# The residual of two blocks of a graph network summed by identity products in TensorE's banks

**Trace summary.** One profiled execution on the slowest core, in us unless ns is written; L12 is line 12 of the kernel. 1 busy time (PEld: TensorE's weight loads), 2 busy tenths in 40 slices (PEclk: granted clock), 3 DMA queues, 4 the chain that ended last, 5 costly groups with the idle time before them and its releaser, 6 DMA issues.

```text
span 248.4 us, 3543 instructions
## 1 busy us (share of the span) xinstructions
PE 234.0 (94%) x1297; PEld 187.6 (76%) x1306; DVE 203.2 (82%) x415; ACT 137.9 (56%) x209; POOL 35.6 (14%) x34
## 2 busy tenths in 40 slices
PE   7998999997999999999999899998999999999990
PEld 3577997797969996895797768965575478999870
DVE  0988997869985998799999789979987579879674
ACT  4177686766983798427393643883265433762200
POOL 4000000650065006500000000000000000083000
PEclk9999999999999999999999999999999999999998
DMA  7999999995996399999909936045064004800001
GB/s 254 402 333 366 360 417 417 355 349 164 382 364 247 135 364 379 423 419 377 424 29 347 412 109 274 3 157 202 1 255 129 0 0 152 357 0 4 0 0 63
DMA packets 12609, 58.53 MB, mean 236 GB/s; under 512 B 2663, under 2 KB 3114, under 8 KB 12458
## 3 DMA queue, kind: packets, MB, share of 16 engines
q1 hardware_dynamic: 12562, 58.30, 61.1%
q10 hardware_dynamic: 30, 0.00, 0.0%
HBM read 57.83 MB, written 0.47 MB: 235 GB/s over the span
## 4 chain that ended last, share of the span: by engine, by line
PE 55%; DVE 24%; DMA 6%; issue 6%; ACT 5%; POOL 2%; SPq 1%; DVEq 0%; POOLq 0%
PE bank L479 10%; DVE lows L1357 8%; PE bank L517 5%; PE bank L519 5%; DMA ring<-in_stream 4%; PE bank L521 4%; PE bank L657 4%; PE bank L655 4%; PE bank L667 4%; DVE stats L1369 3%; PE bank L920 3%; DVE norm L1385 2%; ACT highs L1028 2%; DMA region<-in_rows 2%; POOL rstd L422 2%
## 5 line engine op out<-in xcount | busy, mean ns | idle before, releaser
L1357 DVE TENSOR_TENSOR lows<-ring,highs 128x1536 fp32r<-128x1536 f32 x24 | 48.7, 2062 | 1.4 <-ACT highs L1028 1.1
L1028 ACT CAST highs<-ring 128x1536 fp32r<-128x1536 f32 x30 | 42.9, 1482 | 4.3 <-DMA ring<-in_stream 4.3
L655 PE MATMUL bank<-highs,act_parts 128*128 128x384 f32 x96 | 33.0, 344 | 1.7 <-DVE lows L1357 1.7
L422 POOL TENSOR_TENSOR rstd<-mv,mhalf 128x1 f32<-128x1 f32 x9 | 5.0, 551 | 198.0 <-DVE mv L1376 198.0
L657 PE MATMUL bank<-lows,act_parts 128*128 128x384 f32 x96 | 32.3, 336 | 0.0
L479 PE MATMUL bank<-ring,actT 128*128 128x384 f32 x72 | 25.0, 495 | 0.0
L452 PE MATMUL bank<-warm 128*128 128x512 bf16 x84 | 22.7, 406 | 2.1 <-POOL warm L403 1.3
L428 POOL TENSOR_TENSOR lows<-ring,highs 128x1536 fp32r<-128x1536 f32 x6 | 20.8, 3472 | 10.7 <-DVE act_parts L1475 5.7
L667 PE MATMUL bank<-highs,act_parts 128*128 128x384 f32 x108 | 20.5, 339 | 0.0
L479 PEld LDWEIGHTS bank<-ring,actT 128*128 128x128 f32 x72 | 13.5, 194 | 9.1 <-issue 1.3
L655 PEld LDWEIGHTS bank<-highs,act_parts 128*128 128x128 f32 x96 | 18.1, 188 | 2.4 <-DVE lows L1357 2.4
(11 more groups left out here) (261 smaller groups left out, 483.8 us busy)
## 6 DMA issues: line engine op xcount, KB each, us to landing
ring<-in_stream SPq DMA_DIRECT2D x65, 768.0 KB, 7.1
ring<-in_edge SPq DMA_DIRECT2D x2, 768.0 KB, 8.6
region<-in_att SPq DMA_DIRECT2D x1, 1024.0 KB, 4.6
att_c<-in_att SPq DMA_DIRECT2D x1, 768.0 KB, 9.3
pair<-in_att SPq DMA_DIRECT2D x1, 768.0 KB, 8.6
region<-in_att SPq DMA_DIRECT2D x1, 768.0 KB, 6.3
ring<-in_edge SPq DMA_DIRECT2D x1, 640.0 KB, 11.9
x<-in_x SPq DMA_DIRECT2D x1, 384.0 KB, 3.2
```

The lines of the kernel that those rows point to most:

```text
L655: pe.matmul(bank_[:, 0:HALF], high, highs_r[:, b:b + HALF], start=opens and k == 0, stop=True, skip_group_check=True)
L1028: act.copy(highs_r[:, u], ring[:, u]).then_inc(sem("weight_high"), 1)
L1357: v.tensor_tensor(lows_r[:, u], ring[:, u], highs_r[:, u].bitcast(F32), ALU.subtract).then_inc(sem("weight_low"), 1)
```

**Timings so far.**

- time, median of 3 runs: 250.39 us (249.89 to 251.12)
- the profiled execution: 250.19 us, span 248.4 us, mean granted TensorE clock 0.995
- TensorE products busy: 234.0 us, 94% of the span
- VectorE busy: 203.2 us, 82%
- ScalarE busy: 137.9 us, 56%
- chain that ended last: TensorE 55%, VectorE 24%, DMA 6%, issue 6%, ScalarE 5%

**Task.**

```python
# end of block 0 (L0): nodes come from three message-passing layers
qkv = nodes @ Wqkv.T + bqkv
scores = jnp.einsum('nhd,mhd->hnm', q, k)      # 8 heads of 96
probs = jax.nn.softmax(scores, axis=-1)
attn = jnp.einsum('hnm,mhd->nhd', probs, v).reshape(n, D)
attended = attn @ Wo.T + bo
return nodes + attended

# block 2 (L2): two convolutions, one head
h = gat_conv(x, src, dst, W1, att_src1, att_dst1, b1, n)
h = jax.nn.relu(h)
out = gat_conv(h, src, dst, W2, att_src2, att_dst2, b2, n)   # ends in  alpha @ (h @ W2) + bias

x = _layernorm(x + L0(x, ...), axis=-1)
x = _layernorm(x + L1(x, ...), axis=-1)
x = _layernorm(x + L2(x, ...), axis=-1)
x = _layernorm(x + L3(x, ...), axis=-1)
```

**Change tried.** For the output projection x is no longer added by VectorE: TensorE adds it into the bank as a product of the identity with x, in front of the projection and together with its bias. The same is done for the second half of the second convolution, whose bias rows move ahead of the first convolution. The block's statistics and its normalisation then read the bank where x was summed in it. Banks A[2:4] and G change places in the output projection, A[0:2] and A[2:4] in the second convolution, and the numbers of filling products change. The bf16 copy of the identity and the first mask are made behind the attended heads instead of in front of them.

```diff
--- before.py
+++ after.py
@@ -461,6 +461,11 @@
                 return pe.matmul(dst[:, 0:n], ones3[b:b + 3, :], row3[b:b + 3, bass.ds(at + off, n)],
                                  start=start, stop=stop, skip_group_check=open_group)
 
+            def add_residual(bank_, half):
+
+                return pe.matmul(bank_[:, 0:HALF], ident[:, :], x[:, half * HALF:(half + 1) * HALF],
+                                 start=False, stop=False)
+
             def first_rows(banks, name, at, w, stop=False):
 
                 for half in range(2):
@@ -761,15 +766,17 @@
                                    start=True, stop=True)
                 mm.then_inc(sem("scores"), 1)
             pe.wait_ge(sem("v_nat"), 2)
+            pe.wait_ge(sem("x_sum"), 1)
             for b in range(2):
-                keep_warm(G[0], 2 * W_PROB if b == 0 else W_PROB // 2)
+                if b == 0:
+                    keep_warm(A[0], W_PROB - 1)
+                add_row(G[b], "bo", b * HALF, HALF, start=True, stop=False)
+                add_residual(G[b], b)
                 pe.wait_ge(sem("prob"), b + 1)
                 for h in range(4 * b, 4 * b + 4):
                     mm = pe.transpose(T[b][:, (h % 4) * P:(h % 4 + 1) * P], prob[:, h, :], ident[:, :])
                 mm.then_inc(sem("probT_psum"), 1)
-                if b == 0:
-                    pe.wait_ge(sem("score_shift"), 2)
-                    first_rows(A[2:4], "bo", 0, HALF)
+            pe.wait_ge(sem("score_shift"), 2)
             for b in range(2):
                 pe.wait_ge(sem("probT"), b + 1)
                 for h in range(4 * b, 4 * b + 4):
@@ -780,24 +787,30 @@
                 pe.wait_ge(sem("attended"), half + 1)
                 for c in range(HC):
                     cc = half * HC + c
-                    mm = pe.transpose(G[half][:, c * P:(c + 1) * P], norm[:, cc * P:(cc + 1) * P], ident[:, :])
+                    mm = pe.transpose(A[2 + half][:, c * P:(c + 1) * P], norm[:, cc * P:(cc + 1) * P],
+                                      ident[:, :])
                 mm.then_inc(sem("attnT_psum"), 1)
-            late_project(U_WO, A[2:4], (hid_high, hid_low), "out_proj", ready=
+            late_project(U_WO, G, (hid_high, hid_low), "out_proj", ready=
                          lambda which, k: pe.wait_ge(sem("attnT_" + which), k // HC + 1) if k % HC == 0 else None)
 
 
             def x_transposes(n):
-                banks, filled = (G, A[2]) if n == 2 else (T, A[0] if n == 1 else G[0])
+                banks = G if n == 2 else T
                 if n == 2:
                     first_rows(T, "g1b", 0, 512, stop=True)
-                keep_warm(filled, W_BLOCK + (2, 5, 0)[n])
+                keep_warm(A[0], W_BLOCK + (0, 5, -3)[n])
                 for half in range(2):
                     pe.wait_ge(sem("x_ready"), 2 * n + half + 1)
                     for c in range(HC):
                         cc = half * HC + c
                         mm = pe.transpose(banks[half][:, c * P:(c + 1) * P], x[:, cc * P:(cc + 1) * P], ident[:, :])
                     mm.then_inc(sem("actT_psum"), 1)
-                keep_warm(filled, W_COPY)
+                if n == 1:
+                    for half in range(2):
+                        add_row(A[2 + half], "c2b", half * HALF, HALF, start=True, stop=False)
+                    add_residual(A[3], 1)
+                else:
+                    keep_warm(A[0], W_COPY)
 
             x_transposes(0)
             pe.wait_ge(sem("actT"), 6)
@@ -902,12 +915,11 @@
             def c1_out(k):
                 pe.wait_ge(sem("c1_outT_a" if k < HC else "c1_outT_b"), k % HC + 1)
             terms(hidT, "c2", c1_out)
-            convolve(U_C2, A[2:4], hidT, "c2")
+            convolve(U_C2, A[0:2], hidT, "c2")
             for half in range(2):
                 pe.wait_ge(sem("conv_h"), CONV_H["c2"] + half + 1)
-                pe.matmul(A[half][:, 0:HALF], alphaT4[:, 0, :], h_nat[:, half * HALF:(half + 1) * HALF],
-                          start=True, stop=False)
-                add_row(A[half], "c2b", half * HALF, HALF).then_inc(sem("c2_agg"), 1)
+                pe.matmul(A[2 + half][:, 0:HALF], alphaT4[:, 0, :], h_nat[:, half * HALF:(half + 1) * HALF],
+                          start=False, stop=True).then_inc(sem("c2_agg"), 1)
 
             def residual(cs):
 
@@ -1156,7 +1168,7 @@
             act.copy(probT[:, 0:4, :].rearrange("p h n -> p (h n)"), T[0][:, :]).then_inc(sem("probT"), 1)
             act.wait_ge(sem("probT_psum"), 2)
             act.copy(probT[:, 4:8, :].rearrange("p h n -> p (h n)"), T[1][:, :]).then_inc(sem("probT"), 1)
-            high_copies(0, G, hid_high, "attnT_psum", "attnT_high")
+            high_copies(0, A[2:4], hid_high, "attnT_psum", "attnT_high")
 
             for i, w in enumerate((w_l, w_r)):
                 for q in range(2):
@@ -1259,12 +1271,12 @@
                                bias=cols[:, COL_C1B + c:COL_C1B + c + 1]).then_inc(sem("c1_outT_a"), 1)
             late_high(U_G1 + 3)
             late_high(U_R2 + 1)
-            copy_h(A[2:4], HALF, 0, "c2")
+            copy_h(A[0:2], HALF, 0, "c2")
             raw_logits(1, "c2")
             exponentials(1, "c2")
             late_high(U_R2 + 2)
             copy_alphaT(1, "c2")
-            copy_h(A[2:4], HALF, 1, "c2")
+            copy_h(A[0:2], HALF, 1, "c2")
             late_high(U_R2 + 3)
 
             high_copies(2 * LAYERS + 8, G, act_high, "actT_psum", "act_high")
@@ -1520,7 +1532,8 @@
             low_copies(2 * LAYERS, T, act_high, act_low, "act_high", "act_low")
 
             v.wait_ge(sem("nodes"), 2 * LAYERS + 2)
-            step(v.tensor_tensor(x[:, :], x[:, :], nodes[:, :], ALU.add))
+            v.tensor_tensor(x[:, :], x[:, :], nodes[:, :], ALU.add).then_inc(sem("x_sum"), 1)
+            v.wait_ge(sem("x_sum"), 1)
 
             v.wait_ge(sem("actT_psum"), 2 * LAYERS + 4)
 
@@ -1559,14 +1572,12 @@
                 step(v.tensor_reduce(small[:, 24 + 4 * b:28 + 4 * b], prob[:, 4 * b:4 * b + 4, :], AX.X, ALU.add))
             step(v.reciprocal(small[:, 32:40], small[:, 24:32]))
             late_low(U_WO + 2)
-            v.tensor_copy(identb[:, :], ident[:, :]).then_inc(sem("identb"), 1)
 
             def edge_mask(m, edges):
 
                 v.tensor_scalar(m[:, :, :], edges.unsqueeze(1).broadcast_to([P, 4, P]), 0.5, MASKED,
                                 ALU.is_lt, ALU.mult).then_inc(sem("masks"), 1)
 
-            edge_mask(mask1, cnt)
             for b in range(2):
                 v.wait_ge(sem("attn_psum"), b + 1)
                 v.tensor_tensor(norm[:, b * HALF:(b + 1) * HALF].rearrange("p (h n) -> p h n", h=4),
@@ -1574,21 +1585,27 @@
                                 small[:, 32 + 4 * b:36 + 4 * b].unsqueeze(2).broadcast_to([P, 4, DH]),
                                 ALU.mult).then_inc(sem("attended"), 1)
 
-            def block_end(banks, name, n, weighed_between=()):
+            def block_end(banks, name, n, summed, weighed_between=()):
 
                 for half in range(2):
                     v.wait_ge(sem(name), half + 1)
                     s = slice(half * HALF, (half + 1) * HALF)
-                    step(v.tensor_tensor(x[:, s], banks[half][:, 0:HALF], x[:, s], ALU.add))
-                    half_stats(half, x[:, s], D)
+                    if half in summed:
+                        half_stats(half, banks[half][:, 0:HALF], D)
+                    else:
+                        step(v.tensor_tensor(x[:, s], banks[half][:, 0:HALF], x[:, s], ALU.add))
+                        half_stats(half, x[:, s], D)
                     if half == 0 and weighed_between:
                         weigh("c2", U_C2, weighed_between)
                 row_stats(n)
                 for half in range(2):
                     s = slice(half * HALF, (half + 1) * HALF)
-                    normalise(x[:, s], x[:, s]).then_inc(sem("x_ready"), 1)
-
-            low_copies(0, G, hid_high, hid_low, "attnT_high", "attnT_low")
+                    normalise(x[:, s], banks[half][:, 0:HALF] if half in summed else x[:, s]
+                              ).then_inc(sem("x_ready"), 1)
+
+            v.tensor_copy(identb[:, :], ident[:, :]).then_inc(sem("identb"), 1)
+            edge_mask(mask1, cnt)
+            low_copies(0, A[2:4], hid_high, hid_low, "attnT_high", "attnT_low")
             v.wait_ge(sem("blk_in"), 16)
             v.wait_ge(sem("bd_zero"), 1)
             for i in range(2):
@@ -1596,7 +1613,7 @@
                     v.tensor_copy(bd[q * O1:(q + 1) * O1, i * P + q * O1:i * P + (q + 1) * O1],
                                   blk[q * O1:(q + 1) * O1, i * O1:(i + 1) * O1]).then_inc(sem("bd"), 1)
             weigh("c2", U_C2, range(1))
-            block_end(A[2:4], "out_proj", LAYERS, range(1, 3))
+            block_end(G, "out_proj", LAYERS, range(2), range(1, 3))
             v.wait_ge(sem("x_ready"), 2)
             weigh("c2", U_C2, range(3, 7))
 
@@ -1724,7 +1741,7 @@
```

(2 more changed lines are left out.)

**Forecast.** The prediction took a chain of dependent waits through VectorE, TensorE and ScalarE as the bound, TensorE alone from 169.91 to 193.8 us. Terms -1.2, +0.45 and -0.83 sum to -1.6 us, from 250.39 to 248.8 us, range 247.9 to 250.0.

**Outcome.** Change in run time: -0.58%.

The changed kernel took 248.44 us (median of 8 runs) against 250.14 us for the kernel before in the same runs: a ratio of 0.9942, 95% interval 0.9914 to 0.997. Timed again in five rounds it took 249.48 us against 249.87 us, ratio 0.9981 (0.9951 to 1.0012). The two traces, cut into stages, say what lies behind both figures.

The account below looks back on a forecast made before the run.

Parts of the forecast that it names:

- The mask and the identity copy ahead of the attended heads: Output projection: 0.14 and 0.33 us on the chain move behind the attended heads, into VectorE's wait for copies: -0.47 us.
- The statistics of the projection's second half: Output projection: VectorE alone would gain 1.61 us, but TensorE ends the second half about 145.33 us, leaving 1.4 us.
- From there to block 1: After the projection's statistics: filling products, cut only by two, may eat 0.2 of the 1.4 us, leaving -1.2 us.
- The identity products in the softmax: Ahead of the output projection: two identity products replace filling products in the softmax and cost nothing.
- The bias rows and the identity product ahead of the first convolution: Two bias rows of 0.26 us and an identity product of 0.65 replace two fills, on TensorE's chain: +0.45 us.
- The second convolution: Bias row leaves its place behind each aggregation (-0.26 us), the second half's add goes (-0.57 us): -0.83 us.
- The sum of the convolutions' part: Both convolutions together: +0.45 us ahead of the first and -0.83 us at the second.
- The granted clock, the way to a slower kernel: Fewer fills bridge the softmax; half the output projection at half speed costs 2.9 us, giving 251.7 us; slower: chance 0.06.

**Why the prediction held, and what its sum was made of.**

The main cause of the measured gain is the output projection's part: with x added on TensorE and the mask behind the attended heads, the way from the score maximum to block 1 fell from 19.45 to 18.46 us, and with that part alone the three stages that the change touches were 0.99 us shorter. The convolutions' part adds 0.06 us: alone it left the time at a ratio of 0.9999 (0.9973 to 1.0024). The whole change is worth 1.05 us in these stages, in two traces of either kernel to 0.03 us. The first timing showed 1.70 us. The remaining 0.65 us is outside the stages that the change touches, and timed again the kernel was 0.39 us faster; between timings the medians moved from 250.14 to 249.74 and 249.87 us for the kernel before, and from 248.44 to 249.48 us for the changed one. The start, up to the same instruction, took from 129.92 to 133.13 us over eight traces. That the start made the excess fits these numbers; it was not tested by itself. So the forecast of 248.8 us was close to the measured 248.44 us in part by luck: its -1.6 us was 0.55 us too much for what the change does, and the first timing was off the same way. The mechanism held, and the sizes of three terms did not; 1.05 us are 0.42%, a little under the 0.5% that the forecast counted as faster.

- The mask and the identity copy ahead of the attended heads, forecast at -0.47 us: right. They ran in VectorE's wait for the next copies.
- The statistics of the projection's second half, forecast to start 1.4 us sooner and then to be held by TensorE: right. They started 1.39 us sooner (15.86 to 14.47 us after the score maximum), after 0.30 us of waiting for the bank.
- From there to block 1 the prediction took off 0.2 us, for filling products that end late. This is the term that was furthest off: 0.40 us were lost (3.99 us in place of 3.59), and the transposes of the second half waited for the second normalisation, which ended at 147.20 us, 0.3 us after the fills. The normalisations read the bank now, and a normalisation of 384 fp32 columns took 672 ns from the bank and 479 ns from SBUF. In a kernel whose normalisations read x in SBUF again, which leaves the attention's and the convolution's sums out of what follows, and which ran two fills fewer, the 3.59 us came back and the stage was 0.38 us shorter. The fills stood close behind: had the source alone been changed, by an estimate only 0.14 us would have come back. The Trainium skill (VectorE: DVE Perf Modes, "The perf-mode tier table" and under it "Why PSUM operands drop a tier") states that a single-source fp32 operation such as this one runs at double rate out of SBUF and at single rate as soon as an operand lies in PSUM; the trace agrees in the sign, 672 against 479 ns, a ratio of 1.4 and not 2 for the whole instruction.
- The identity products in the softmax, forecast as free: right. They ran in place of fills, and the attended heads came as early as the mask's move alone allows.
- The bias rows and the identity product ahead of the first convolution, forecast at +0.45 us: +0.62. The term was mis-sized. The rows and the product took 1.27 us in place of 1.17 (the product 0.84 on the chain, not 0.65; why it took longer no wait in the trace shows) and began 0.1 us later. With the identity product alone taken away the stage was 19.51 us, as before: the two bias rows are free there, and the product is all of the cost.
- The second convolution, where the bias row leaves the place behind each aggregation and one add goes, forecast at -0.83 us: -0.68. Again it was the normalisation of the second half out of the bank: with SBUF as its source the stage fell by another 0.18 us. Three fills fewer at this block's end belong to the gain; the forecast did not name them.
- The sum of the convolutions' part was forecast at -0.38 us and was -0.06. The identity product there costs 0.62 us on TensorE, which is on the chain, to save 0.43 us behind VectorE. Moving the bias rows alone was better by 0.19 us in these two stages; the whole time of that kernel, 249.05 us, can't show so little.
- The granted clock, the way to a slower kernel: it didn't fall. It was 1.00, the higher level, over each of the three stages in both kernels, though 14 filling products were left out (78 in place of 92, counted by their weight loads).

**What to carry to other kernels.**

An add that moves from VectorE into an accumulating bank is free only where TensorE would idle or fill; where TensorE is the chain, it costs about the product's time, here 0.62 us against 0.43 us saved. When the sum stays in the bank, count what its later readers pay: the operation that disappears (0.57 us) and the slower read of the next one (0.19 us) belong in the same sum. A change of 0.4% is read from stages between fixed instructions, which repeated to 0.03 us between two traces of the same kernel here (0.11 us was the most by which two kernels differed in a stage with the same instructions), sooner than from whole times that vary by more than the change.

**What the hardware showed that was not expected.**

- The source of the normalisation mattered by 0.19 us for 384 columns (672 against 479 ns), while the statistics took the same 0.57 us from a bank and from SBUF.
- The landing of the first weight load varied by 1.28 us between two executions of the same instructions, and the products behind it, at a granted clock of 0.76 in place of 1.00 after 2.68 us of idling, by another 1.40 us. Nothing later took the late start back: the two traces of the kernel before differ by 2.18 us at the score maximum and by 2.2 us in the span.
